# Attention with the first half's shift issued before the projection, mask products that wait for each half's exponentials, and BF16 maxima

### What does this kernel compute?

```python
# x is (4, 1024, 256), ctx_1024 (4, 77, 256), 16 heads of 16
def _L0_xattn_ref(queries, keys, values, attn_mask, W_q, b_q, W_k, b_k, W_v, b_v, W_o, b_o):
    Q = _split_heads(queries @ W_q + b_q)
    K = _split_heads(keys @ W_k + b_k)
    V = _split_heads(values @ W_v + b_v)
    scale = 1.0 / np.sqrt(HD)
    scores = jnp.einsum('bhqd,bhkd->bhqk', Q, K) * scale
    scores = jnp.where(attn_mask, jnp.float32(-1000000000.0), scores)
    probs = jax.nn.softmax(scores, axis=-1)
    ctx = jnp.einsum('bhqk,bhkd->bhqd', probs, V)
    ctx = ctx.transpose(0, 2, 1, 3).reshape(queries.shape[0], queries.shape[1], D)
    return ctx @ W_o + b_o
# _L1_xattn_ref: the same without a mask
x = x + _L0_xattn_ref(_layernorm(x, axis=-1), ctx_1024, ctx_1024, mask_SxS2_bk1, ...)
x = x + _L0_ffn_ref(_layernorm(x, axis=-1), ...)
x = x + _L1_xattn_ref(_layernorm(x, axis=-1), ctx_1024, ctx_1024, ...)
x = x + _L1_ffn_ref(_layernorm(x, axis=-1), ...)
```

### Which lines change?

The maxima `mx` and the negative identity become BF16, so the shift's products are BF16 products. On TensorE, the shift of the first half stands before the projection of tile t-3 and the shift of the second half stays behind it. In the masked stage the mask products of groups 0 and 1 wait for the exponentials of the first half alone, those of groups 2 and 3 for the second half; before, all waited for both. The unmasked stage waits for both, as before.

```diff
--- before.py
+++ after.py
@@ -154,7 +154,7 @@
     before = always("before", [P, P], BF16)
     head_of_row = always("head_of_row", [P, HH])
     side_of_row = always("side_of_row", [P, 2])
-    minus_ident = always("minus_ident", [P, P], F32R)
+    minus_ident = always("minus_ident", [P, P], BF16)
     head_of_pair = always("head_of_pair", [P, PCH, HEADS])
     expert_id = always("expert_id", [P, EXPERTS])
     pair_id = always("pair_id", [P, TILES, TOPK])
@@ -722,7 +722,7 @@
         PR = [space(st, "PR", [P, HEADS, KPAD]) for _ in range(2)]
         PHT = [space(st, "PHT", [P, PCH, P], F16) for _ in range(2)]
         PLT = [space(st, "PLT", [P, PCH, P], F16) for _ in range(2)]
-        mx = [space(st, "mx", [P, HEADS], F32R) for _ in range(2)]
+        mx = [space(st, "mx", [P, HEADS], BF16) for _ in range(2)]
         rden = space(st, "rden", [P, HEADS])
         CX = [space(st, "CX", [P, HEADS, HD]) for _ in range(2)]
         CT = space(st, "CT", [P, KC, P])
@@ -796,7 +796,8 @@
                     if h == 0 and not below(t, 2):
                         dve.wait_ge(shifted, 2 * t - 2)
                     m = mx[u][:, h * HH:(h + 1) * HH].rearrange("p (r j) -> p r j", r=2)
-                    dve.tensor_reduce(m, half(h), X_AXIS, ALU.max).then_inc(max_ready, 1)
+                    with nc.allow_low_precision("any shift near the maximum gives the same quotient"):
+                        dve.tensor_reduce(m, half(h), X_AXIS, ALU.max).then_inc(max_ready, 1)
 
                 def low(t, u, g):
                     lo, hi = CHUNKS[g]
@@ -882,13 +883,15 @@
             def _(pe):
                 def scores(t, u):
                     b = t // BT
-                    if not below(t, 1):
-                        pe.wait_ge(expd, 2 * t)
                     if masked:
                         for r in range(GROUPS):
+                            if t and r % 2 == 0:
+                                pe.wait_ge(expd, 2 * t - 1 + r // 2)
                             pe.matmul(psS[:, r, 0:GW].rearrange("p (j k) -> p j k", k=KEYW)[:, :, 0:KEYS], ident_b[:],
                                       mask8[:, t % BT:t % BT + 1, :].to_broadcast([P, HG, KEYS]),
                                       start=True, stop=False, skip_group_check=True)
+                    elif t:
+                        pe.wait_ge(expd, 2 * t)
                     for c in range(KC):
                         for r in range(GROUPS):
                             rows = slice(r * GROUP, (r + 1) * GROUP)
@@ -953,12 +956,13 @@
                     if ok(t):
                         turn_probs(t, u, 0)
                         turn_probs(t, u, 1)
+                    if ok(t + 1):
+                        shift(t + 1, 1 - u, 0)
                     if ok(t - 3):
                         project(t - 3)
                     if from_end(t, TILES, 1):
                         tail.tensor(pe, t - TILES)
                     if ok(t + 1):
-                        shift(t + 1, 1 - u, 0)
                         shift(t + 1, 1 - u, 1)
                     if ok(t):
                         turn_probs(t, u, 2)
```

### Where does the old version spend its time?

The page is one execution under the profiler, slowest core; times in us unless marked ns, Lnnn a source line. Parts: engine busy times, 40 slices in busy tenths (PEclk is TensorE's granted clock), DMA queues, the critical chain, the costliest instruction groups (busy, mean ns, idle before and its releaser), DMA issues. The chain is left out here.

```text
span 1355.2 us, 26011 instructions
## 1 busy us (share of the span) xinstructions
PE 1171.5 (86%) x8528; PEld 809.4 (60%) x8528; DVE 765.3 (56%) x2032; ACT 512.9 (38%) x1049; POOL 407.9 (30%) x495
## 2 busy tenths in 40 slices
PE   7699999686483399999999437899989999999998
PEld 4378888454251277777778324788855555555554
DVE  4177778585462156666656495788873434244331
ACT  6555555222130034443433136566642222222221
POOL 5260000466755345555545344600000000000000
PEclk9899999797796799999999769899999999999999
DMA  9199100262244555445444291000000000000000
GB/s 176 16 299 395 62 2 2 82 109 85 96 161 147 185 156 153 150 142 159 146 129 134 96 371 54 14 2 2 2 1 1 16 16 16 1 15 15 16 16 16
DMA packets 100754, 123.94 MB, mean 91 GB/s; under 512 B 33984, under 2 KB 76051, under 8 KB 100631
## 3 DMA queue, kind: packets, MB, share of 16 engines
q1 hardware_dynamic: 86807, 87.98, 22.2%
q0 software_dynamic: 13824, 34.38, 7.2%
HBM read 61.78 MB, written 64.72 MB: 93 GB/s over the span
## 5 line engine op out<-in xcount | busy, mean ns | idle before, releaser
L1847 PE MATMUL psA<-H,B 128*128 128x512 f16 x1024 | 223.5, 379 | 0.0
L1774 DVE SCALAR_TENSOR_TENSOR H<-psA,H 128x512 f16<-128x512 f32 x128 | 88.3, 690 | 209.9 <-ACT H L1815 209.9
L1533 POOL DMA_INDIRECT y_rows<-YB,pair x160 | 155.9, 974 | 151.4 <-DVE YB L1588 87.0
L1815 ACT ACTIVATE H<-psA 128x512 f16<-128x512 f32 x128 | 76.4, 597 | 254.4 <-PE psA L1847 254.4
L1847 PEld LDWEIGHTS psA<-H,B 128*128 128x128 f16 x1024 | 100.1, 98 | 119.4
L1643 PE MATMUL psH<-W,XT 128*128 x640 | 168.8, 387 | 1.6 <-issue 1.1
L203 POOL TENSOR_SCALAR var<-mv 128x4 f32<-128x4 f32 x32 | 13.6, 425 | 508.7 <-DVE mv L197 507.6
L1206 POOL DMA_INDIRECT x_rows<-XN,slot_s x128 | 128.3, 1003 | 71.5 <-issue 44.5
L806 DVE TENSOR_TENSOR PLT<-psT,PHT 128x512 f16<-128x512 f32 (+1 forms) x192 | 114.2, 597 | 37.9 <-ACT PHT L857 37.4
L857 ACT ACTIVATE PHT<-psT 128x512 f16<-128x512 f32 (+1 forms) x192 | 94.2, 525 | 101.5 <-PE psT L916 101.5
L1643 PEld LDWEIGHTS psH<-W,XT 128*128 128x128 f32 x640 | 110.8, 193 | 13.3 <-issue 4.1
(11 more groups left out here) (249 smaller groups left out, 2035.3 us busy)
## 6 DMA issues: line engine op xcount, KB each, us to landing
XG<-x_rows SPq DMA_DIRECT2D x160, 134.0 KB
y_rows<-zero_row SPq DMA_DIRECT2D x4, 4096.0 KB, 27.4
G<-y_rows SPq DMA_DIRECT2D x7, 2048.0 KB, 10.2
x_rows<-zero_row SPq DMA_DIRECT2D x33, 134.0 KB, 8.6
X<-in_x SPq DMA_DIRECT2D x8, 512.0 KB, 7.0
QT<-in_w SPq DMA_DIRECT2D x1, 4096.0 KB
out_x<-OUT SPq DMA_DIRECT2D x8, 512.0 KB
y_rows<-YB,pair POOLq DMA_INDIRECT x160
```

The source lines that it names most:

```text
L1533: pool.indirect_dma_start(y_rows[:, :], bass.IndirectOffsetOnAxis(ap=pair[u // HALF][:, u % HALF:u % HALF + 1], axis=0), YB[u][:], None, b ...
L1774: dve.scalar_tensor_tensor(out=H[layer][1][:, o], in0=psA[k % 4][:], scalar=0.0, in1=H[layer][0][:, o], op0=ALU.max, op1=ALU.subtract).the ...
L1847: last = pe.matmul(psA[k % 4][:], W[:, c, o * P:(o + 1) * P], src[part][:, c], start=n == 0, stop=n == 2 * n_in - 1)
```

### What were the times without the change?

| | |
|---|---|
| median of 3 runs | 1359.13 us (1346.79, 1359.13, 1359.93) |
| profiled execution | 1356.9 us, span 1355.2 us, mean granted clock 0.934 |
| busy in the span | PE 1171.5 us (86%), PEld 809.4 (60%), DVE 765.3 (56%), ACT 512.9 (38%), POOL 407.9 (30%) |
| masked attention | about 65 to 231 us |
| unmasked attention | about 840 to 999 us |
| 830 to 990 us | PE busy 151.27 of 160.00 us, PEld 125.05, DVE 122.97, ACT 98.59 |
| line 799, maxima, 128 instructions | 96.1 us busy, mean 793 ns, 31.8 us idle before |
| line 849, exponentials, 128 instructions | 81.7 us busy, mean 689 ns, 33.0 us idle before |

### Faster or slower?

The kernel now needs 0.63% more time.

The changed kernel takes 1364.8 us (median of 42 runs, 1351.34 to 1379.35), the kernel before, run beside it, 1356.4 us (42 runs). The ratio is 1.0063, interval 1.0043 to 1.0082: slower by about 8.5 us, 5.8 to 11.1. The profiled execution took 1366.8 us, with a span of 1365.0 us and a mean granted clock of 0.932.

The account below looks back on a forecast made before the run. The prediction took TensorE to bound both attention stages, with VectorE's low part capping the gain. It summed 0.05 us x 64 tiles = 3 us of 1359, forecasting 1356 us, range 1347 to 1362, with 0.84 chance of within 1%.

Parts of the forecast that it names:

- TensorE sets the pace, it is busy for 151.75 of 155 us: Both attention stages, 64 query tiles of about 5 us: TensorE bounds them, and the chain of exponentials is only just hidden.
- BF16 takes 0.17 us of shift products off TensorE: Four shift products per tile, spanning 0.88 us, become almost as short as four BF16 mask products at 0.71 us.
- At most 0.06 us of it can be cashed in, by VectorE's low part: Transposes' third part: VectorE's first low part plus signal ends at 154.72, the weight load starts at 154.78, capping the saving per tile.
- The sum of 3 us gained: Whole kernel: 0.05 us saved in each of 64 tiles, 3 us of 1359.
- The masks' finer wait and the earlier exponentials only widen slack: Attention tiles: both act at a wait that costs nothing now, so they add no saving.
- TensorE's stop ahead of the shift (0.1 us): First shift before the projection: TensorE stands up to 0.1 us per tile for the maximum, leaving 0.07 to 0.17 us saved.
- The way to a slower end: Stop at first shift exceeds the saving, later projection delays residual and low parts: 0.1 us a tile, about 1365 us.

### Why was the prediction wrong?

**The main cause.** The change makes the kernel 0.63% slower (0.43% to 0.82%) because the shift that was moved ahead of the projection delays the projection, the projection delays VectorE's residual, and TensorE's transposes of the context wait for that residual. In the masked attention the residual ends 2.62 us behind the start of the tile's maxima instead of 2.43, the transposes start 2.76 us behind it instead of 2.58, and a tile takes 5.26 us instead of 5.08; in the unmasked one 4.72 instead of 4.54 and 4.67 in turn, 4.61 on average. From the first to the last tile's maxima that is 6.8 us in both stages together, of a loss of about 8.5 us by the ratio; where the rest went is open. The move alone, with nothing else of the change, was 1.0% slower (0.5% to 1.6%) at 5.36 us a tile; all but the move ran as before, ratio 0.9999 (0.9967 to 1.0032), at 5.08 us a tile. Putting the residual one place later on VectorE, without any change to TensorE's program, lengthened a tile from 5.08 to 5.67 us.

**"TensorE sets the pace, it is busy for 151.75 of 155 us": wrong, and the root of the miss.** The rows of matmuls overlap, so this share does not say that the engine never waits: in the kernel before, the row of the shift ends at 154.95, behind the start of the next one at 154.81 (the third part's transposes), although that one had waited for VectorE's low part. When half of the projection's work was left out of the changed kernel, 0.43 us a tile, the tile became shorter by 0.18 us only, back to 5.08. The chain in force before the change is VectorE's two maxima (1.51 us), first low part (0.68 us) and residual (0.41 us), which overlap a little and end 2.43 us behind the tile's start, then about 0.15 us to the start of the context's transposes, and 2.50 us of TensorE until the next maxima. In the changed kernel its first part is the first maximum, the moved shift and the projection, and the residual behind them ends at 2.62 us. The 2.50 us were the same within 0.01 us in the masked attention of six kernels, whose tiles ran from 5.08 to 5.67 us.

**"BF16 takes 0.17 us of shift products off TensorE": right in the rows, worth nothing where it stood.** With BF16 and the shift in its old place, the four products spanned 0.70 instead of 0.88 us, and the weight load behind them waited 0.16 us more for VectorE's low part. Only where the moved shift stood alone, waiting for its maximum, did BF16 shorten the tile: 5.36 us with F32R, 5.26 us with BF16. The weight load of a shift product took 98 ns instead of 189. By the Trainium skill, "TensorE: Matmul & The Clock Gate", section "Weight-path perf modes — Fast Weight Load (FWL) and DoubleRow", a load of 128 weights that are not FP32 is a fast one, measured there at about twice the speed; the trace agrees, with 98 ns against 189.

**"At most 0.06 us of it can be cashed in, by VectorE's low part": the right bound with a wrong signal.** The signal of 0.06 us was read behind a maximum (68.32 to 68.38) and used behind a low part. From a low part to the weight load that waits for it 0.12 us pass (154.66 to 154.78 in the kernel before), and as much from the residual to the load of the context's transposes (154.99 to 155.11). With half of the projection left out, the two stand in one tile: 0.06 us behind the second maximum (150.84 to 150.90) and 0.12 us behind the low part (151.44 to 151.56). So the 0.06 us of slack was none. The sum of 3 us gained should have been zero before any cost of the move was counted.

**"The masks' finer wait and the earlier exponentials only widen slack": held for the masks, and for the exponentials in the masked attention only.** All of the change but the move left time and distances as they were. The earlier exponentials come with the move. With the context's transposes put behind the products with the values, the change left the masked tile at 5.00 to 5.01 us, but it shortened the unmasked one from 4.57 us on average to 4.46. In the order as given the residual's wait covers that gain.

**The step that failed for the sign: the move was priced by TensorE's stop ahead of the shift (0.1 us) and not by what the projection releases.** The projection started 1.14 us behind the maxima's start instead of 0.83, and ended at 2.16 instead of 1.86 us. VectorE was ready for the residual at 2.02 us (the residual's old start). Of the 0.3 us of delay the first part fell into that slack, and the residual started 0.18 us late, at 2.20 us. The shift itself came near where it was expected: its weight load starts 0.85 us behind the maxima's start (154.24 us), where 0.82 was forecast. The stop ahead of it cost nothing of its own: with the context's transposes behind the products with the values, it was still there, and the change cost at most 0.01 us a masked tile (5.00 without it, 5.01 with it), where it costs 0.18 in the given order.

**The way to a slower end was named, with 1365 us, and given too little weight.** It had the late projection delay the residual, which happened, but it expected the damage through the low parts behind the residual. Those had slack: the idle time in front of the low parts fell from 37.9 to 16.6 us in the whole kernel. The damage came through TensorE's wait for the residual, which stands in the code of `turn_context` and was not followed. That 1365 us lies so near the measured 1364.8 is luck: it is 0.1 us a tile by another path, counted from a median of 1359.13 us, where the longer series of the kernel before gives 1356.4. The range of 1347 to 1362 us ended below the measured 1364.8.

**Why such a wait is there.** The context's transposes and the projection write two halves of one PSUM tile, `psM`. The residual reads one half while the transposes would write the other. By the Trainium skill, "PSUM — Partial Sum Buffer", section "PSUM bank collisions raise a hardware error", two engines must not use one bank on the same partitions at once, even at different addresses, so such waits go by bank. No run here shows a collision, since all of them kept the wait. What they show is its price: it ties the transposes to the residual of another tile, whose data they do not need.

### What carries over to other kernels?

Before moving work in one engine's stream, follow what each displaced instruction releases on the other engines, up to the next wait of the first engine for them, two steps further than the instruction itself; the wait that costs may guard only a shared bank. A busy share near 100% on an engine with pipelined rows is no proof that it sets the pace: measure a chain instead, from one fixed event of a tile to the next, and see whether some wait starts the same time after its releaser in every tile. An earlier exponential was worth nothing here while the chain ran through the residual; in the unmasked attention it paid 0.11 us a tile once the transposes that wait for the residual stood later.

### What did the runs show of the hardware?

- The profile left 56 waits of the context's weight loads, 0.31 us each, without a releaser ("issue"). They were waits for VectorE: in the run with the residual put later, the same place has 0.72 us of "issue" on the weight load and 0.51 us against the residual on the matmul. Idle time with that name on a weight load is worth checking against the other engines' ends.
- From the end of a residual or a low part on VectorE to the weight load that waited for it, 0.11 to 0.12 us passed (154.99 to 155.11 before, 156.01 to 156.12 after), and 0.06 us from the end of a maximum, in the first tile (68.32 to 68.38) and in the steady tiles of the kernel with half the projection (150.84 to 150.90). The shift waits for one semaphore and the transposes for two, and the releasing instruction is another one; which of the two makes the difference was not tried.
- A pair of shift products that stands alone spans 0.53 us in F32R and 0.44 us in BF16. Behind the projection, four of them span 0.88 and 0.70 us. The maxima took the same time with either type of result, 793 and 794 ns.
